# An attention stage in another order: values and scaling by four heads, keys rotated like queries

## The chip, the cores and the metric

One core of a Trainium2 chip runs the whole program. The metric is the time of one execution on the device, in microseconds, as the median of several runs. The engines are TensorE (PE in the profile, its weight loads PEld), VectorE (DVE), ScalarE (ACT), GpSimd (POOL) and SyncE (SP), which issues DMAs. Each engine works through its own instructions in program order; between engines they are ordered by semaphores.

## The reference

A "macaron" block on x of 8 sequences x 256 tokens x 128 channels: half a mixture-of-experts layer, attention, and half the same mixture-of-experts layer again, each on a layer norm of x and added to x. The change touches the attention alone:

```python
q = (x @ Wq).reshape(B, T, 16, 64).transpose(0, 2, 1, 3)   # B = 8, T = 256
k = (x @ Wk).reshape(B, T, 4, 64).transpose(0, 2, 1, 3)
v = (x @ Wv).reshape(B, T, 4, 64).transpose(0, 2, 1, 3)
k, v = jnp.repeat(k, 4, axis=1), jnp.repeat(v, 4, axis=1)
def _apply_rope(x, cos, sin):
    x1, x2 = x[..., ::2], x[..., 1::2]
    return jnp.concatenate([x1 * cos - x2 * sin, x1 * sin + x2 * cos], axis=-1)
q, k = _apply_rope(q, cos, sin), _apply_rope(k, cos, sin)
att = jnp.einsum('bhtd,bhsd->bhts', q, k) / math.sqrt(64)
att = jax.nn.softmax(jnp.where(tril, att, -jnp.inf), axis=-1)
y = jnp.einsum('bhts,bhsd->bhtd', att, v).transpose(0, 2, 1, 3).reshape(B, T, 1024)
return y @ Wo
```

## The kernel before

The program is written engine by engine: each engine has its own list of instructions, and the order in these lists, with the semaphore waits in them, sets the order of all work. There is no scheduler. The three parts ffn(0), attention() and ffn(1) stand one behind the other on every engine. In the mixture-of-experts parts nothing changes.

The attention takes the eight sequences ("batches") one after the other, and in each the 16 heads as eight pairs, one pair per attention_step(b, p). All arithmetic is in float32. A pair's two heads lie in the two halves of the 128 partitions. The first batch and the last are written out, the six between them are a loop of three passes with two batches each. Work of several pairs is in flight at once. In step p of batch b:

- TensorE (L704) makes the scores of pair p (qk, L640: first 128 queries against 128 keys, then 128 queries against all 256, into one PSUM bank for each head). It then transposes the probabilities of the first head of pair p - 1 (L657, three 128x128 transposes) and, in four of the eight steps, projects queries (q_proj, L629, two products into bank 2). Then come the transposes of the inverse row sums of pair p - 2 (inverse_rows, L666), its value products (pv, L675, four products into bank 6, of which the second half of the columns holds the inverse rows), in steps 1 and 2 the projection of keys and values of the next batch (kv_proj, L616), in steps 4 and 6 the key transposes (k_transposes, L622), then the transposes of the second head of pair p - 1, and the output product of pair p - 3 (o_proj, L689).
- VectorE (L1267) takes the row maxima of both heads (row_max, L1231). The instruction that does it is given no semaphore wait here; the wait for its scores stands ahead of the operation before it, scale_y (L1221), which multiplies the value product of pair p - 2 by the inverse rows. VectorE also inverts the row sums, multiplies queries by cosines (L1190), adds the sine part (L1196), copies keys and values out of PSUM (copy_kv, L1203) and the transposed keys (copy_kT, L1210).
- ScalarE (L871) copies the transposed probabilities out of PSUM (copy_p, L859), makes the exponentials with their row sums (exps, L848: two activations a head), copies the projected queries (copy_q, L840) and the inverse rows (copy_inverse, L865).
- GpSimd (L383) multiplies the swapped query halves by the sines (L369), widens the inverse row sums to 64 columns (widen, L375) and rotates the keys (rotate_keys, L352), which lie token by token here.
- SP (L307) swaps the halves of each query head by four DMAs between buffers in SBUF.

All projections and the key transposes go through PSUM bank 2 one after the other. Each use waits until the copy of the use before it is done. A list gives their order in a batch, and use(b, name) gives the count to wait for:

```python
BODY = ("q2", "kv0", "kv1", "q3", "kT0", "q0", "kT1", "q1")
Q_STEP = {1: (0, 2), 3: (0, 3), 5: (1, 0), 7: (1, 1)}
```

## Time and profile before

| | us |
|---|---|
| median of 3 runs | 540.14 (537.82 to 540.53) |
| the profiled execution | 538.48 |
| its span, first to last instruction | 536.7 |
| TensorE busy | 447.2 (83%) |
| VectorE busy | 338.1 (63%) |
| ScalarE busy | 306.4 (57%) |
| GpSimd busy | 199.8 (37%) |

The profile is that of one execution. TensorE's matmuls are pipelined and the records of their ends are modelled, so its busy time is not a measure of its speed. By the chain of waits, which is followed back from the last instruction, 65% of the span are TensorE's. The attention stage runs from the first score product (146.48 us after the start) to some 10 us after the last (412.39). Of the 40 slices of the page, those of the stage show TensorE busy for 90% or more, and the granted clock at full speed but for the stage's beginning. A time below is in us from the start of the span; in a line the time of the start comes first, then the duration, the engine, the line of the kernel and the operation, then what ended the idle time ahead of it.

### The profile page before, as it was taken

Reading aid. Unit: us, or ns where it says so; the run is one execution under the profiler, and the core shown is the slowest. Engines: PE = TensorE matmul, PEld = TensorE weight load, DVE = VectorE, ACT = ScalarE, POOL = GpSimd, SP = SyncE. Lnnn points to the kernel's source line nnn. Section 1 sums busy time; section 2 is a strip of 40 time slices with the busy share of each in tenths; the row PEclk is TensorE's granted clock in tenths of the full one; section 3 lists DMA queues with packets and bytes.
Section 4 is the critical chain, followed back from the end, with each engine's and each line's share of the span. In section 5 each row is a group of like instructions: output and inputs, shape, how many; then the busy total and the mean of one; then the engine's idle time right before and its main releaser. Section 6 shows DMA issues by size and latency. Waiting matters only on the chain.

```text
span 536.7 us, 11191 instructions
## 1 busy us (share of the span) xinstructions
PE 447.2 (83%) x3234; PEld 312.3 (58%) x3248; DVE 338.1 (63%) x1430; ACT 306.4 (57%) x995; POOL 199.8 (37%) x250
## 2 busy tenths in 40 slices
PE   0945799985589999999999999999999665579995
PEld 0834667651356666666676766666666435467763
DVE  4798476635666565566565656656566389666662
ACT  1417443321278778787787877877888440833331
POOL 2004775003154373544644536346233000677200
PEclk9975699996589999999999999999999895579999
DMA  8933322000011011111111010110110021122102
GB/s 264 412 117 70 80 73 56 1 1 1 20 41 40 22 40 26 35 34 29 35 25 40 20 41 20 39 40 20 40 29 14 1 79 40 52 77 73 38 1 79
DMA packets 24066, 29.04 MB, mean 54 GB/s; under 512 B 7888, under 2 KB 18256, under 8 KB 23760
## 3 DMA queue, kind: packets, MB, share of 16 engines
q1 hardware_dynamic: 20800, 21.41, 14.0%
q0 software_dynamic: 3072, 6.30, 4.3%
q10 hardware_dynamic: 144, 0.76, 0.4%
q8 instruction: 20, 0.33, 0.2%
q14 instruction: 30, 0.25, 0.2%
HBM read 15.87 MB, written 4.19 MB: 37 GB/s over the span
## 4 chain that ended last, share of the span: by engine, by line
PE 65%; DVE 16%; issue 6%; ACT 5%; POOL 4%; DMA 2%; DVEq 1%; ACTq 0%; SPq 0%; POOLq 0%
PE bank L571 11%; PE bank L684 9%; PE bank L662 7%; PE bank L653 5%; PE bank L635 5%; PE bank L650 5%; PE bank L696 5%; POOL bufB L347 4%; PE bank L620 4%; PE bank L671 4%; DVE bufB L1228 3%; PE bank L558 3%; PE bank L534 2%; DVE xn L958 2%; PE bank L547 1%
## 5 line engine op out<-in xcount | busy, mean ns | idle before, releaser
L347 POOL DMA_INDIRECT bufB<-gather_table,token_u x64 | 65.6, 1026 | 97.1 <-DVE token_u L1048 78.5
L863 ACT COPY bufB<-bank 128x384 f32<-128x384 f32 x128 | 61.2, 478 | 46.5 <-PE bank L662 37.8
L1228 DVE TENSOR_TENSOR bufB<-bank,bufB 128x256 f32<-128x256 f32 x64 | 27.2, 425 | 92.3 <-PE bank L653 82.5
L381 POOL TENSOR_TENSOR inv_wide<-rinv,const 128x256 f32<-128x256 f32 x64 | 49.2, 769 | 80.8 <-DVE rinv L1219 80.8
L662 PE MATMUL bank<-const,bufC 128*128 128x128 f32 x384 | 68.7, 288 | 0.0
L571 PE MATMUL bank<-bufA,bufB 128*128 128x256 bf16 (+1 forms) x370 | 62.0, 324 | 4.8 <-issue 4.2
L372 POOL TENSOR_TENSOR bufA<-bufA,const 128x512 f32<-128x512 f32 x32 | 43.4, 1356 | 56.9 <-DMA bufA<-bufA 56.9
L856 ACT ACTIVATE bufC<-bufB,nmax 128x256 f32<-128x256 f32 x128 | 63.9, 499 | 0.0
L662 PEld LDWEIGHTS bank<-const,bufC 128*128 128x128 f32 x384 | 41.8, 141 | 34.8 <-issue 28.2
L854 ACT ACTIVATE bufC<-bufB,nmax 128x128 f32<-128x128 f32 x128 | 52.2, 408 | 11.8 <-DVE nmax L1238 11.2
L571 PEld LDWEIGHTS bank<-bufA,bufB 128*128 128x128 bf16 x384 | 37.4, 98 | 28.9 <-issue 4.3
L1238 DVE CUSTOM_DVE_ANT_0 bufB<-bank,const 128x256 f32<-128x256 f32 x128 | 53.6, 419 | 0.0
L653 PE MATMUL bank<-bufC,bufA 64*128 64x256 f32 x256 | 39.4, 385 | 0.0
L696 PE MATMUL bank<-wo,bufB 128*128 128x128 f32 x256 | 39.3, 276 | 0.0
L1235 DVE CUSTOM_DVE_ANT_0 bufB<-bank,const 128x128 f32<-128x128 f32 x128 | 35.3, 276 | 4.5 <-PE bank L653 4.3
L635 PE MATMUL bank<-xnT,wq 128*128 (+1 forms) x128 | 35.9, 406 | 1.3 <-DVE hT L1208 0.8
L696 PEld LDWEIGHTS bank<-wo,bufB 128*128 128x128 f32 x256 | 33.7, 192 | 0.3 <-issue 0.3
L671 PE MATMUL bank<-const,inv_wide 128*128 128x128 f32 x128 | 25.8, 283 | 9.6 <-DVE bufB L1228 9.6
L429 PE MATMUL bank<-const,xn 128*128 128x128 f32 x48 | 11.2, 382 | 26.9 <-DVE xn L958 26.9
L650 PE MATMUL bank<-bufC,bufA 64*128 64x128 f32 x256 | 32.1, 328 | 0.7 <-DVE nmax L1238 0.7
L1102 DVE TENSOR_TENSOR hidden<-hg,bank 64x256 f32<-64x256 f32 x32 | 13.4, 419 | 29.8 <-ACT hg L816 29.5
L684 PE MATMUL bank<-bufB,bufC 128*64 128x256 f32 (+1 forms) x256 | 28.6, 345 | 0.0
(139 smaller groups left out, 911.1 us busy)
## 6 DMA issues: line engine op xcount, KB each, us to landing
bufA<-bufA SPq DMA_DIRECT2D x128, 64.0 KB, 2.0
w_gu<-gate_up_dram SPq DMA_DIRECT2D x1, 4096.0 KB, 12.7
w_down<-down_dram SPq DMA_DIRECT2D x1, 2048.0 KB, 17.1
gather_table<-xn SPq DMA_DIRECT2D x2, 1024.0 KB, 10.9
x<-x_dram SPq DMA_DIRECT2D x4, 256.0 KB, 6.5
gather_table<-wdense SPq DMA_DIRECT2D x2, 512.0 KB, 3.8
bufB<-gather_table,token_u POOLq DMA_INDIRECT x64, 2.7
const<-shape_constants_dram ACTq DMA_DIRECT2D x1, 741.5 KB, 5.2
```

The lines of the kernel that those rows point to most:

```text
L347: nc.gpsimd.indirect_dma_start(out=rows[:, j, :], out_offset=None, in_=table, in_offset=bass.IndirectOffsetOnAxis(ap=token_u[:, j:j + 1], ...
L571: last = mm(bank[NEAR_BANK[b]][:, 0:cols.stop - cols.start], yw[:, 4 * c + q, part, :], near_onehot[:, c % 2, q, cols], start=(c == 0 and ...
L635: last = mm(bank[2][:, k * T:(k + 1) * T], wq[:, 4 * g + 2 * k:4 * g + 2 * k + 2, :].rearrange("p h d -> p (h d)"), xs, start=True, stop=True)
L650: mm(banks[k][:, 0:P], qT[halves[k], p, 0:P], kT[halves[k], slot, p // 4, 0:P], start=True, stop=True)
L653: last = mm(banks[k][:, P:3 * P], qT[halves[k], p, P:T], kT[halves[k], slot, p // 4, :], start=True, stop=True)
L662: last = nc.tensor.transpose(bank[4 + h % 2][:, t * P:(t + 1) * P], pr[:, h % 4, t * P:(t + 1) * P], ident)
L684: last = mm(o[:, 0:T] if kt == 0 else o[:, P:T], kvn[slot][:, kt, G * D + g * D:G * D + (g + 1) * D], pt[:, 0:T] if kt == 0 else pt[:, T:3 ...
L696: last = mm(bank[7][:, j * C:(j + 1) * C], yT[:, q, j * P:(j + 1) * P], wo[:, q, :], start=(q == 0 and j == 0), stop=(q == PAIR - 1 and j ...
L854: nc.scalar.activation(pr[:, r, 0:P], sm[:, k, 0:P], ACT.Exp, bias=nmax[:, k, 0:1], scale=-1.0, accum_out=sums[:, 0:1])
L856: nc.scalar.activation(pr[:, r, P:3 * P], sm[:, k, P:3 * P], ACT.Exp, bias=nmax[:, k, 1:2], scale=-1.0, accum_out=sums[:, 1:2]).then_inc(s ...
L863: nc.scalar.copy(pT[:, h % 4, :], bank[4 + h % 2][:, 0:3 * P]).then_inc(s_pt, 1)
L1238: vec.tensor_tensor_reduce(out=sm[:, k, P:3 * P], in0=s[:, P:3 * P], in1=causal, scale=-0.125, scalar=3e38, op0=ALU.add, op1=ALU.min, accu ...
```

## The change

In words:

- Keys are projected like queries, channels on the partitions (two products of 256 columns), and get the same rotation: swap by DMA, sines on GpSimd, cosines on VectorE. The key transposes, the key rotation token by token and their buffers go. Values are projected alone, both token halves into one bank.
- The copy of a projection that the swap DMAs read (raw) is made by VectorE, not by ScalarE; the cosine product reads PSUM bank 2. The sum of the two parts is made by GpSimd. The x copy goes from ScalarE to GpSimd.
- Value products, inverse rows and scale_y take two pairs (four heads) at a time, in the odd steps; scale_y and the copy of inverse rows are 512 columns wide. The inverse rows move from bank 6 to bank 2, as uses r0 to r3 of it. Both output products of a quad stand in the even step after.
- On TensorE the transposes of the first head of pair p - 1 stand ahead of the scores of pair p, where they stood behind them.
- The wait for the next scores (scores_ready) stands ahead of the last of VectorE's wide operations in a step.
- At the end of the stage the last output products stand behind the last layer-norm transposes of the first three groups.

The core of the diff:

```diff
+        BODY = ("q2", "r3", "k", "q3", "r0", "v", "q0", "r1", "q1", "r2")
+        PROJ_STEP = {0: "q2", 1: "k", 2: "q3", 3: "v", 4: "q0", 6: "q1"}
...
+            def add_sines(b, half, odd, name, k_slot, first=False, last=False):
+                r = raw_slot(odd, name, last)
+                wait(pool, s_swap[r], swaps(half, odd, name, last))
+                nc.gpsimd.tensor_tensor(q_swap[:, r, :, :], q_swap[:, r, :, :],
+                                        sin_q.unsqueeze(1).to_broadcast([P, 2, T]), ALU.mult).then_inc(s_sin, 1)
...
+                nc.gpsimd.tensor_tensor(out, out, q_swap[:, r, :, :], ALU.add).then_inc(s_rot, 1)
...
+            def inverse_rows(b, q, use_at):
+                wait(pe, s_wide, b * PAIR + (2 * q + 2))
+                wait(pe, s_pcopy, use_at)
+                for i in range(2):
+                    for j in range(TPB):
+                        last = nc.tensor.transpose(bank[2][:, (i * TPB + j) * P:(i * TPB + j + 1) * P],
...
                 def attention_step(b, p, slot, first=False, last=False, tail=False):
+                    has_t = (p >= 1 or not first) and (p < 1 or not tail)
+                    if has_t:
+                        p_transposes(b, 2 * p - 2)
                     if not tail:
-                        qk(b, p, slot, first)
-                    if (p >= 1 or not first) and (p < 1 or not tail):
-                        p_transposes(b, 2 * p - 2)
...
+                        qk(b, p, slot, first, last)
+                    q = (p - 3) // 2
+                    if p % 2 == 1 and (q >= 0 or not first):
+                        pv(b, q, slot if q >= 0 else 1 - slot)
+                    if p % 2 == 0 and (p >= 4 or not first):
+                        o_proj(b, p - 4)
+                        o_proj(b, p - 3)
+                    if has_t:
                         p_transposes(b, 2 * p - 1)
+                    if p % 2 == 1 and (q >= 0 or not first):
+                        inverse_rows(b, q, TAIL_R3 if tail else use(b, f"r{q % 4}", last=last))
+                    if not tail and p in PROJ_STEP and (not last or PROJ_STEP[p] in ("q2", "q3")):
+                        project(b, PROJ_STEP[p], first, last)
...
+                def copy_inverse(b, q, use_at):
+                    wait(act, s_proj, use_at + 1)
+                    wait(act, s_y, b * QUAD + (q - 1))
+                    nc.scalar.copy(inv_rows[:, q % 2, :], bank[2][:, :]).then_inc(s_pcopy, 1)
...
+                    exps(b, 2 * p)
                     if not before_first:
                         copy_p(b, 2 * p - 1)
+                    q = (p - 3) // 2
+                    if p % 2 == 1 and (q >= 0 or not first):
+                        copy_inverse(b, q, use(b, f"r{q % 4}", last=last))
+                    exps(b, 2 * p + 1)
...
+                def copy_and_cosines(b, odd, name, k_slot, first=False, last=False, next_scores=None):
...
+                    vec.tensor_copy(q_raw[:, r, :, :].rearrange("p k t -> p (k t)"), bank[2][:, :]).then_inc(s_raw, 1)
+                    scores_ready(next_scores)
...
+                    vec.tensor_tensor(out, bank[2][:, :].rearrange("p (k t) -> p k t", t=T),
+                                      cos_q.unsqueeze(1).to_broadcast([P, 2, T]), ALU.mult).then_inc(s_pcopy, 1)
...
+                    if p % 2 == 1 and (q >= 0 or not first):
+                        scale_y(b, q, use(b, f"r{q % 4}", last=last), upcoming if name is None else None)
+                    if name == "v":
+                        copy_v(b, 1 - odd, upcoming)
+                    elif name is not None:
+                        copy_and_cosines(b, odd, name, 1 - odd, first, last, upcoming)
+                    elif p % 2 == 0:
+                        scores_ready(upcoming)
```

How the instructions stand at three places of the loop, before and now. First TensorE from the end of step 1 into step 2, before: L662 are transposes of probabilities, L696 the output product, L650 and L653 score products.

```order
L662 MATMUL bank5<-const,bufC 128x128 [waits pT,exp]
L662 MATMUL bank5<-const,bufC 128x128 x2
L696 MATMUL bank7<-wo,bufB 128x128 [waits yT]
L696 MATMUL bank7<-wo,bufB 128x128
L260 REGISTER_ALU
L260 REGISTER_ALU [waits q_rotated]
L650 MATMUL bank0<-bufC,bufA 128x128 [waits row_max]
L650 MATMUL bank1<-bufC,bufA 128x128
L653 MATMUL bank0<-bufC,bufA 128x256
L653 MATMUL bank1<-bufC,bufA 128x256
L662 MATMUL bank4<-const,bufC 128x128 [waits pT,exp]
L662 MATMUL bank4<-const,bufC 128x128 x2
```

The same place now: L698 are the inverse transposes, L652 the key projection, L688 transposes of probabilities, L676 and L679 score products.

```order
L698 MATMUL bank2<-const,bufC 128x128 [waits projection_copied]
L698 MATMUL bank2<-const,bufC 128x128 x3
L253 REGISTER_ALU
L652 ISA [waits projection_copied]
L652 MATMUL bank2<-xnT,wkv 128x256 x2
L253 REGISTER_ALU
L688 MATMUL bank4<-const,bufC 128x128 [waits pT,exp]
L688 MATMUL bank4<-const,bufC 128x128 x2
L253 REGISTER_ALU
L676 MATMUL bank0<-bufC,bufA 128x128 [waits row_max,rotated]
L676 MATMUL bank1<-bufC,bufA 128x128
L679 MATMUL bank0<-bufC,bufA 128x256
```

The transposes that wait for the exponentials (exp, into bank 4) now stand ahead of the scores, and between the inverse transposes and the projection into the same bank nothing is left but the wait for the copy (projection_copied). TensorE in step 6 behind its scores, before: L671 are the inverse transposes, L684 value products.

```order
L653 MATMUL bank0<-bufC,bufA 128x256
L653 MATMUL bank1<-bufC,bufA 128x256
L662 MATMUL bank4<-const,bufC 128x128 [waits pT,exp]
L662 MATMUL bank4<-const,bufC 128x128 x2
L260 REGISTER_ALU
L671 MATMUL bank6<-const,inv_wide 128x128 [waits yT,inverse_widened]
L671 MATMUL bank6<-const,inv_wide 128x128
L684 MATMUL bank6<-bufB,bufC 64x256 [waits pT]
```

And now, with L724 the output products:

```order
L679 MATMUL bank0<-bufC,bufA 128x256
L679 MATMUL bank1<-bufC,bufA 128x256
L253 REGISTER_ALU
L724 MATMUL bank7<-wo,bufB 128x128 [waits yT]
L724 MATMUL bank7<-wo,bufB 128x128
L724 MATMUL bank7<-wo,bufB 128x128 [waits yT]
L724 MATMUL bank7<-wo,bufB 128x128
L253 REGISTER_ALU
L688 MATMUL bank5<-const,bufC 128x128 [waits pT,exp]
L688 MATMUL bank5<-const,bufC 128x128 x2
```

Ahead of the instruction that waits for yT, which scale_y writes, the transposes stood; now nothing does. VectorE from the end of step 5 into step 6, before: L1228 is scale_y, L1235 and L1238 are row maxima.

```order
L260 ISA [waits scores_psum,inverse_rows,y_psum]
L1228 TENSOR_TENSOR bufB<-bank6,bufB 128x256 [waits exp]
L1235 ISA bufB,nmax<-bank0,const 128x128
L1235 ISA nmax 128x1
L1238 ISA bufB,nmax<-bank0,const 128x256
```

And now, with L1229 scale_y, L1237 and L1240 row maxima:

```order
L253 REGISTER_ALU [waits y_psum]
L253 REGISTER_ALU [waits projection_copied]
L253 ISA [waits scores_psum]
L1229 TENSOR_TENSOR bufB<-bank6,bufB 128x512 [waits exp]
L1237 ISA bufB,nmax<-bank0,const 128x128
L1237 ISA nmax 128x1
L1240 ISA bufB,nmax<-bank0,const 128x256
```

The wait for the next scores stands ahead of scale_y as before, and scale_y has twice the columns.

## Rows read from the trace of the kernel before

**Rows 1.** Busy by stretch: length, busy us (and instructions) by engine, granted clock, DMA share, GB/s.

```profile
146.48:179.33 32.85, 30.72 (x212) 20.73 (x211) 19.31 (x88) 25.80 (x86) 15.56 (x21) 0.90 0.14 33
179.33:385.21 205.88, 196.75 (x1490) 136.13 (x1489) 124.64 (x558) 160.52 (x559) 99.36 (x132) 1.00 0.13 32
385.21:412.39 27.18, 25.61 (x205) 17.72 (x204) 18.35 (x95) 22.61 (x80) 8.73 (x10) 1.00 0.13 30
```

**Rows 2.** In order of time, a step without projection (start, duration, engine, line, idle before).

```profile
399.35 1.02 DVE L1200 TENSOR_TENSOR bufA<-bufA 128x512 f32<-128x512 f32 x1
...
400.73 0.48 ACT L863 COPY bufB<-bank 128x384 f32<-128x384 f32 x1 [0.20 <-PE bank L662]
...
401.06 0.30 PEld L650 LDWEIGHTS bank<-bufC,bufA 64*128 64x128 f32 x4
...
401.10 0.38 ACT L869 COPY bufB<-bank 128x256 f32<-128x256 f32 x1
...
401.39 0.60 PE L653 MATMUL bank<-bufC,bufA 64*128 64x256 f32 x4
...
401.92 0.55 PE L662 MATMUL bank<-const,bufC 128*128 128x128 f32 x3
...
402.21 0.42 DVE L1228 TENSOR_TENSOR bufB<-bank,bufB 128x256 f32<-128x256 f32 x1 [0.89 <-PE bank L653]
...
402.55 0.28 DVE L1235 CUSTOM_DVE_ANT_0 bufB<-bank,const 128x128 f32<-128x128 f32 x1
402.75 0.20 PEld L671 LDWEIGHTS bank<-const,inv_wide 128*128 128x128 f32 x2 [0.52 <-issue]
...
403.12 0.87 PE L684 MATMUL bank<-bufB,bufC 128*64 128x256 f32 x8
...
403.22 0.40 ACT L854 ACTIVATE bufC<-bufB,nmax 128x128 f32<-128x128 f32 x1 [0.23 <-DVE nmax L1238]
...
403.92 0.31 PEld L662 LDWEIGHTS bank<-const,bufC 128*128 128x128 f32 x3 [0.17 <-issue]
...
404.19 0.53 PEld L696 LDWEIGHTS bank<-wo,bufB 128*128 128x128 f32 x4
...
404.84 0.30 PEld L650 LDWEIGHTS bank<-bufC,bufA 64*128 64x128 f32 x4
```

**Rows 3.** In order of time, step 1 of batch 1, around the key and value projection.

```profile
185.11 0.66 DVE L1200 TENSOR_TENSOR bufA<-bufA 128x512 f32<-128x512 f32 x1
185.14 0.41 ACT L854 ACTIVATE bufC<-bufB,nmax 128x128 f32<-128x128 f32 x1
...
186.03 0.56 ACT L845 COPY bufA<-bank 128x512 f32<-128x512 f32 x1
...
186.65 0.30 PEld L620 LDWEIGHTS bank<-wkv,xb 128*128 128x128 f32 x2 [0.56 <-ACT bufA L845]
```

**Rows 4.** Groups by shape, batches 1 to 6: busy us, mean ns, idle before.

```profile
L372 POOL TENSOR_TENSOR bufA<-bufA,const 128x512 f32<-128x512 f32 x24 | 33.2, 1385 | 31.8 <-DMA bufA<-bufA 31.8
...
L1208 DVE COPY hT<-bank 128x512 f32<-128x512 f32 x6 | 4.2, 692 | 6.8 <-PE bank L620 6.8
```

**Rows 5.** In order of time, a transpose that waits for its exponentials.

```profile
169.20 0.40 ACT L854 ACTIVATE bufC<-bufB,nmax 128x128 f32<-128x128 f32 x1 [0.23 <-DVE nmax L1238]
...
170.26 0.31 PEld L662 LDWEIGHTS bank<-const,bufC 128*128 128x128 f32 x3 [0.17 <-ACT bufC L856]
```

**Rows 6.** In order of time, a query projection without a wait behind it.

```profile
176.42 1.03 PE L635 MATMUL bank<-xnT,wq 128*128 128x256 f32 x4
...
177.29 0.38 PE L671 MATMUL bank<-const,inv_wide 128*128 128x128 f32 x2
```

**Rows 7.** In order of time, a sine product on GpSimd behind its swap.

```profile
182.73 1.27 POOL L372 TENSOR_TENSOR bufA<-bufA,const 128x512 f32<-128x512 f32 x1 [4.29 <-DMA bufA<-bufA]
```

**Rows 8.** Busy by stretch, two stretches of the second expert stage.

```profile
460.00:477.00 17.00, 11.61 (x85) 9.21 (x86) 9.30 (x39) 10.05 (x49) 13.12 (x13) 0.50 0.28 77
477.00:490.00 13.00, 11.37 (x98) 8.73 (x99) 10.13 (x25) 5.86 (x12) 9.96 (x10) 0.99 0.27 75
```

More of the change, by code:

```diff
@@ L383, in attention_batch, with copy_x @@
[L383 to L384 removed]
+                nc.gpsimd.tensor_tensor(inv_wide[:, q, p % 2, :, :, :], inverse, one, ALU.mult).then_inc(s_wide, 1)
+            def copy_x(b):
+                src = xnT[:, b * T:(b + 1) * T] if isinstance(b, int) else xnT[:, bass.ds(b * T, T)]
+                nc.gpsimd.tensor_copy(xb[:, :], src).then_inc(s_xb, 1)
+            def attention_batch(b, half, odd, last=False, first=False):
                 if not first:
[L386 to L387 removed]
+                    widen(b, -1, 0)
```

404 lines of the change are left out of this document (171 added, 233 removed).

## The prediction

> **What bounds the kernel now.** I read the busy table by stretches first. The attention stage is cut at the first score product of batch 0, of batch 1, of batch 7 and of the last step: 32.85, 205.88 and 27.18 us, TensorE busy some 95% at full clock in the last two [rows 1]. Batches 1 to 6 thus take 205.88 / 6 = 34.31 us each, or 4.29 us for each of the eight steps (one pair of heads a step). That looks like a TensorE limit, but busy time there is modelled, so I read one step without a projection in order of time [rows 2].
>
> I set time zero, called S, where a step's score products end: 401.39 + 0.60 = 401.99. Then: scale_y, which stands behind a wait for these scores, starts at S + 0.22 (402.21); the row maxima follow 0.34 later (402.55); the next product that depends on scale_y, the inverse transposes L671, loads at S + 0.76 (402.75), though the transposes before them were through at about 402.25 (three, 0.11 apart, from 401.92). So TensorE stands some 0.50 us, and then runs without a gap to the next scores (404.84). The step takes 404.84 - 401.06 = 3.78 us, and its ring is scores, scale_y, inverse transposes, value products, transposes, output product, scores. A step with a projection of queries fills the gap. The second kind of stall is in step 1 [rows 3]: the key and value projection loads only at 186.65, right behind ScalarE's copy out of the same bank (186.03 + 0.56), which itself stood behind the exponentials of that step (from 185.14). So what bounds the stage is the order of waits in rings; TensorE's own work is 3.78 - 0.50 = 3.28 us a step plus projections.
>
> **The change part by part.** *1. The ring of a plain step.* Now the transposes of a head pair's first head stand ahead of the next scores. They wait for the exponentials of the scores just made, so a new ring closes within one step: scores, VectorE's operation, row maxima, exponentials, transposes, scores. Its terms: S to VectorE 0.22 [rows 2]. Then one 512-wide operation (cosines, v copy or scale_y), which carries the wait for the scores and so always runs between scores and row maxima, where a 256-wide one ran: the trace has no multiplication of this width out of PSUM; the nearest row is the copy of the same width out of the same bank, 0.69 [rows 4], less the 0.08 by which a following operation overlaps (402.21 + 0.42 against 402.55): 0.61. Bounds: 0.34 (the 256-wide scale_y) and 0.94 (a 512-wide addition L1200 of 1.02, beside which GpSimd worked) [rows 2]. Row maxima to exponentials 0.67 (402.55 to 403.22). Exponentials to a transpose that waits for them 1.06 (169.20 to 170.26) [rows 5]. Transposes to the score products' load: the group takes 0.55, and at a change of tile shape the next load starts 0.07 before the group before it ends (403.12 + 0.87 against 403.92), so 0.48. Load to S: 401.06 to 401.99, 0.93. Sum 0.22 + 0.61 + 0.67 + 1.06 + 0.48 + 0.93 = 3.97 us, against 3.78 before; it holds in steps 2, 4, 5 and 7. TensorE's other work (about 2.2 us of it between S and the transposes) hides in it.
> For that multiplication the Trainium skill (VectorE: DVE Perf Modes, section "The TRN2 errata — SBUF-src ops pay a fixed extra latency per instruction") states 120 cycles plus the width out of PSUM and 58 plus the width out of SBUF at 0.96 GHz; by it the operation would take an estimated 0.66 us and the ring 3.94. The trace's form of this width out of SBUF takes 0.66 (185.11) and the PSUM copy 0.69 [rows 3, 4], half the page's difference; by the page the time below would come out some 2 us lower.
>
> *2. Scaling by four heads.* In steps 5 and 7 no projection is left on VectorE, so scale_y itself waits for the next scores, and the two output products of steps 6 and 0, which TensorE now reaches right after these scores, wait for it: S + 0.22 + 0.69 + 0.12 (402.63 to 402.75) = S + 1.03. From there eight products 0.11 apart (0.94 with the first), three transposes 0.33, a query projection 0.87 (176.42 to 177.29) [rows 6], to the next transposes at S + 3.17; then 0.42 and 0.93 to S' = 4.52 us.
>
> *3. Projections behind ScalarE's copy.* Inverse rows and projections now share bank 2. In steps 1 and 3 the inverse transposes are followed at once by the projection of keys and of values, which must wait until ScalarE has copied the inverse rows. ScalarE reaches this copy late: exponentials start at S + 0.22 + 0.61 + 0.67 = 1.50, take 0.89 (185.14 to 186.03) [rows 3], the copy of transposed probabilities 0.37 (400.73 to 401.10) [rows 2], the inverse copy of 512 columns 0.56 and 0.06 to the load [rows 3]: S + 3.38. TensorE has nothing else in its order from about S + 2.2 on (two value products of 0.75, transposes 0.28, inverse transposes 0.45). Then projection 0.87, transposes and scores 0.42 + 0.93: 5.60 us.
>
> *4. What goes.* The key transposes (four 128-wide products a batch), three changes of tile shape in two steps (eight become five, 0.09 us each as I estimate from the loads of 404.19 to 404.84), copy_q and the x copy on ScalarE, the key rotation on GpSimd. All shorten work that the rings hide, so I cost them at nothing. If the rings were not there, TensorE's floor would be 8 x (3.28 - 0.14) + 6 x 0.87 = 30.3 us a batch.
>
> *5. What GpSimd and SP get.* Five sine products and five additions of 512 columns a batch, 1.27 each (the product's row [rows 7], mean 1.39 [rows 4]; bounds 0.56, ScalarE's copy of this width, and 2.8, twice the mean), and five swaps instead of four. From raw copy to rotated: wait for the swap (4.29 in that row), 1.27, 1.27: some 7 us, 8.5 with the upper bound, and widenings queued behind it. Each rotated block is used four steps or more after its projection, over 16 us: hidden. GpSimd is busy for 99.36 / 6 = 16.6 us a batch now [rows 1], and 10 x 1.27 come in the place of 4 x 1.39 and the key rotation: it stays well under 36.
>
> *Sum.* A batch: 4 x 3.97 + 2 x 4.52 + 2 x 5.60 = 36.12 us, against 34.31: +1.81, for six batches +10.9. Batch 7 has neither keys nor values to project: 2 x 4.52 + 4 x 3.97 + 3.55 (one step in which nothing stands before the row maxima, so TensorE's own order decides) = 28.5 against 27.18, +1.3. Batch 0 starts at half clock (0.90 of it granted on average) [rows 1]; without value work in its first steps I take 2 x 4.4 + 4 x 3.97 + 4.52 + 5.60 = 34.8 against 32.85, +2. Prologue: key transposes go, three rotations come: 0 (an estimate, -1.5 to +2). Tail: the last output products come after the last normalised group, but ScalarE's root earlier: +1 (an estimate, -1 to +3). The profiled execution took 538.48 us (the median of the runs is 1.7 higher): 538.5 + 10.9 + 1.3 + 2 + 1 = 553.7, **say 553.5**.
>
> **The rivals.** *A, faster: the stalls of parts 2 and 3 don't come*, because ScalarE, relieved of 3.0 us a batch (four query copies of 0.56 and eight inverse copies of 0.38 against four of 0.56 [rows 2, 3]), takes the inverse copy before the exponentials matter. Then a batch is 8 x 3.97 = 31.8, 2.5 less than now, some 18 us in all: 521. For it: ScalarE is 78% busy [rows 1]. Against: the order on ScalarE is fixed, and the same stall is there in step 1 [rows 3]. It decides where the two stalls of part 3 fall below 0.7 us each.
> *B, no change*: the 512-wide operation nearer to its lower bound, 0.34, takes 0.27 from each step, 2.2 a batch: some 537 to 541. Against: the 0.69 row.
> *C, slower still: the clock.* TensorE's work becomes 30.3 of 36.1 us, 84%, with gaps of 1.1 and 1.3 us. In the expert stage it ran at half clock with 68% busy, and at 0.99 with 87% [rows 8]; 84% lies nearer the latter. One batch of eight at half clock adds 30.3 less the 5.8 it idles: +25, 579. The Trainium skill (TensorE: Matmul & The Clock Gate, Part 1) says that the gate is shut by default and activity opens it; the rows agree that the less busy stage has the lower level.
> *D, slower: GpSimd falls behind.* If additions cost twice their row, the widenings and rotations miss some steps: 565. Against: 16 us of room.
>
> **How the numbers follow.** The likeliest, 553.5, has 0.78 (its own range 548 to 560); A 0.08, B 0.05, C 0.06, D 0.03. Range 540 to 563: it leaves out A and C and a little of D, and B is at its edge. 0.5% (2.7 us) is what a measurement here can tell from no change: faster 0.09, same 0.05, slower 0.86.
>
> **What would show it.** Right: batches of about 36.1 us; steps 1 and 3 the longest, near 5.6, with the projections' loads released by ScalarE's inverse copy; output products of steps 6 and 0 released by scale_y; transposes released by the exponentials in the other steps; row maxima always behind a 512-wide operation of about 0.69. Wrong: plain steps well under 3.9 us, a projection that follows the inverse transposes without a gap, a TensorE stall on the rotated keys or queries, or a granted clock under 1.00 between batches 1 and 7.

## The result, and the profile after

The changed kernel takes 552.7 us (median of 4 runs, 551.88 to 554.14), the kernel before 539.92 beside it: a ratio of 1.025, with a 95% interval of 1.022 to 1.028. It is 12.8 us slower; 553.5 was forecast. The profiled execution has a span of 550.4 us against 536.7, so the traces have to account for 13.7 us.

Busy time by stretch, in the kernel after; columns as in [rows 1]. The cuts stand again at the first score product of batch 0, of batch 1, of batch 7 and of the last step:

```profile
146.15:179.09 32.94, 29.32 (x210) 20.09 (x209) 19.66 (x86) 20.88 (x78) 17.16 (x18) 0.95 0.21 49
179.09:393.63 214.54, 187.96 (x1489) 137.44 (x1489) 120.35 (x528) 138.75 (x505) 106.93 (x114) 1.00 0.16 37
393.63:421.50 27.87, 23.92 (x199) 17.53 (x198) 16.95 (x90) 20.62 (x75) 11.80 (x13) 1.00 0.09 21
```

Beside [rows 1], TensorE works less in batches 1 to 6 (187.96 against 196.75 us) and so do VectorE (120.35 against 124.64) and ScalarE (138.75 against 160.52), and still the stretch is 8.66 us longer at the same clock of 1.00: the loss is waiting. A batch takes 214.54 / 6 = 35.76 us instead of 34.31. Batch 0 is 0.1 longer, batch 7 0.7, the time ahead of batch 0 0.3 shorter. From the first score product of the last step to the end it is 550.4 - 421.5 = 128.9 against 124.3 us, 4.6 longer.

A plain step of the kernel after, step 2 of batch 4, in order of time (start, duration, engine, line, operation, idle before), to be laid beside [rows 2]:

```profile
296.59 0.49 PE L676 MATMUL bank<-bufC,bufA 64*128 64x128 f32 x4
...
296.92 0.60 PE L679 MATMUL bank<-bufC,bufA 64*128 64x256 f32 x4
...
297.67 0.69 DVE L1204 TENSOR_TENSOR bufC<-bank,const 128x512 f32<-128x512 f32 x1 [0.52 <-PE bank L679]
298.28 0.28 DVE L1237 CUSTOM_DVE_ANT_0 bufB<-bank,const 128x128 f32<-128x128 f32 x1
...
298.95 0.40 ACT L869 ACTIVATE bufC<-bufB,nmax 128x128 f32<-128x128 f32 x1 [1.77 <-PE bank L688]
...
299.98 0.31 PEld L688 LDWEIGHTS bank<-const,bufC 128*128 128x128 f32 x3 [0.59 <-ACT bufC L871]
...
300.46 0.30 PEld L676 LDWEIGHTS bank<-bufC,bufA 64*128 64x128 f32 x4 [0.17 <-issue]
```

The scores end at S = 297.52. VectorE, idle for 0.52 us, starts the 512-wide cosines (L1204) 0.15 later; the row maxima follow after 0.61, the exponentials after another 0.67, and the transposes (L688), for which TensorE stands, 1.03 later. The next scores load 0.48 behind them. The exponentials' row names TensorE's transposes, but the ones for which its code waits there are those of four heads earlier, long done; what it waits for is the row maxima. Step length 300.46 - 296.59 = 3.87 us.

The two other kinds of step, in order of time, both in batch 4: the output products of step 0 behind the scaling, the keys' and the values' projections behind ScalarE's inverse copy (the place of [rows 3]):

```profile
287.51 0.69 DVE L1229 TENSOR_TENSOR bufB<-bank,bufB 128x512 f32<-128x512 f32 x1 [2.08 <-PE bank L679]
...
288.25 0.97 PEld L724 LDWEIGHTS bank<-wo,bufB 128*128 128x128 f32 x8 [1.30 <-DVE bufB L1229]
...
293.55 0.60 PE L698 MATMUL bank<-const,bufC 128*128 128x128 f32 x4
...
294.48 0.58 ACT L884 COPY bufB<-bank 128x512 f32<-128x512 f32 x1
...
295.21 1.13 PE L652 MATMUL bank<-xnT,wkv 128*128 x4 [1.05 <-ACT bufB L884]
```

TensorE stands 1.05 us ahead of the key projection, 0.90 ahead of the output products.

### The profile page after: what moved, and what is told of

Its sections match the earlier page's. It is cut to its first block, busy times and chain, and to the rows that moved or that the text cites. A ratio compares the mean times of both kernels' runs of the same rounds, so it can differ in the third digit from the quotient of the medians.

```text
span 550.4 us, 10927 instructions
## 1 busy us (share of the span) xinstructions
PE 438.8 (80%) x3248; PEld 315.6 (57%) x3248; DVE 332.9 (60%) x1390; ACT 277.6 (50%) x923; POOL 211.6 (38%) x226
## 3 DMA queue, kind: packets, MB, share of 16 engines
HBM read 15.87 MB, written 4.19 MB: 36 GB/s over the span
## 4 chain that ended last, share of the span: by engine, by line
PE 53%; DVE 20%; issue 10%; ACT 8%; POOL 4%; DMA 2%; DVEq 1%; ACTq 0%; SPq 0%; POOLq 0%
PE bank L593 11%; PE bank L688 7%; PE bank L724 6%; PE bank L679 5%; PE bank L676 5%; PE bank L652 5%; POOL bufB L361 4%; ACT bufC L871 3%; PE bank L580 2%; DVE bufB L1229 2%; PE bank L556 2%; PE bank L712 2%; DVE xn L963 2%; DVE bufB L1240 2%; PE bank L643 2%
## 5 line engine op out<-in xcount | busy, mean ns | idle before, releaser
L393 POOL TENSOR_TENSOR bufC<-rinv,const 128x256 f32<-128x256 f32 x64 | 39.2, 612 | 97.7 <-DVE rinv L1222 97.7
L377 POOL TENSOR_TENSOR bufA<-bufA,const 128x512 f32<-128x512 f32 x40 | 51.0, 1274 | 55.0 <-DMA bufA<-bufA 55.0
L688 PE MATMUL bank<-const,bufC 128*128 128x128 f32 x384 | 66.6, 282 | 5.0 <-ACT bufC L871 4.0
L593 PE MATMUL bank<-bufA,bufB 128*128 128x512 bf16 (+1 forms) x384 | 65.0, 326 | 3.9 <-issue 3.9
L878 ACT COPY bufB<-bank 128x384 f32<-128x384 f32 x128 | 59.6, 465 | 10.9 <-PE bank L688 10.9
L688 PEld LDWEIGHTS bank<-const,bufC 128*128 128x128 f32 x384 | 43.7, 141 | 24.6 <-ACT bufC L871 13.7
L1229 DVE TENSOR_TENSOR bufB<-bank,bufB 128x512 f32<-128x512 f32 x32 | 22.1, 692 | 55.3 <-PE bank L679 31.6
L1240 DVE CUSTOM_DVE_ANT_0 bufB<-bank,const 128x256 f32<-128x256 f32 x128 | 53.7, 420 | 0.0
L724 PE MATMUL bank<-wo,bufB 128*128 128x128 f32 x256 | 37.8, 292 | 16.7 <-DVE bufB L1229 16.7
L1201 DVE COPY bufA<-bank 128x512 f32<-128x512 f32 x40 | 27.6, 691 | 37.1 <-PE bank L652 35.8
L712 PE MATMUL bank<-bufB,hT 128*64 128x256 f32 (+1 forms) x512 | 50.0, 339 | 0.0
L724 PEld LDWEIGHTS bank<-wo,bufB 128*128 128x128 f32 x256 | 31.8, 196 | 28.0 <-DVE bufB L1229 23.7
L712 PEld LDWEIGHTS bank<-bufB,hT 128*64 128x64 f32 x512 | 32.4, 139 | 20.3 <-issue 6.4
L383 POOL TENSOR_TENSOR bufA<-bufA 128x512 f32<-128x512 f32 x32 | 40.6, 1270 | 4.5 <-POOL bufA L377 3.9
L679 PE MATMUL bank<-bufC,bufA 64*128 64x256 f32 x256 | 38.9, 381 | 0.0
L1237 DVE CUSTOM_DVE_ANT_0 bufB<-bank,const 128x128 f32<-128x128 f32 x128 | 34.8, 272 | 3.3 <-PE bank L679 3.3
L652 PE MATMUL bank<-xnT,wq 128*128 (+1 forms) x128 | 35.9, 406 | 1.1 <-DVE hT L1211 0.8
```

The costliest lines, as they stand in the source:

```text
L377: nc.gpsimd.tensor_tensor(q_swap[:, r, :, :], q_swap[:, r, :, :], sin_q.unsqueeze(1).to_broadcast([P, 2, T]), ALU.mult).then_inc(s_sin, 1)
L593: last = mm(bank[NEAR_BANK[b]][:, 0:cols.stop - cols.start], yw[:, 4 * c + q, part, :], near_onehot[:, c % 2, q, cols], start=(c == 0 and ...
L652: last = mm(bank[2][:, k * T:(k + 1) * T], w[:, k * P:(k + 1) * P], xs, start=True, stop=True)
L679: last_mm = mm(banks[k][:, P:3 * P], qT[halves[k], p, P:T], kT[halves[k], slot, p // 4, :], start=True, stop=True)
L688: last = nc.tensor.transpose(bank[4 + h % 2][:, t * P:(t + 1) * P], pr[:, h % 4, t * P:(t + 1) * P], ident)
L712: last = mm(o if kt == 0 else o[:, P:T], v[:, slot, kt, g * D:(g + 1) * D], pt[:, 0:T] if kt == 0 else pt[:, T:3 * P], start=(kt == 0), st ...
```

## The experiments

All edits are to the changed kernel unless it says "before". The table gives medians (before was 538.6 to 539.0 beside the runs) and the eight steps of batch 4 in each trace, from first score product to first score product; it is what most verdicts rest on.

| kernel | us | steps 0 to 7 of batch 4 | batch |
|---|---|---|---|
| before | 538.8 | 3.75 5.44 4.62 4.14 3.93 4.14 4.03 4.14 | 34.20 |
| after | 552.7 | 4.44 5.73 3.87 5.63 3.87 3.88 4.44 3.95 | 35.80 |
| 1: transposes behind the scores | 537.0 | 4.11 5.59 3.42 5.51 3.42 3.70 4.11 3.70 | 33.55 |
| 2: inverse copy earlier | 548.8 | 4.44 5.45 3.88 5.35 3.88 3.88 4.44 3.95 | 35.25 |
| 3: wait behind the wide operation | 527.2 | 3.75 5.44 3.47 5.35 3.47 3.55 3.75 3.55 | 32.33 |
| 4: tail order | 549.0 | as after | 35.80 |
| 5: edits 1, 2, 3, 4 | 528.8 | 3.75 5.59 3.42 5.50 3.42 3.70 3.75 3.70 | 32.84 |
| 6: edits 2, 3, 4 | 523.9 | 3.75 5.45 3.46 5.36 3.46 3.55 3.75 3.55 | 32.33 |
| 10: 6 and inverse transposes first | 515.7 | 3.47 5.12 3.47 5.03 3.47 3.55 3.46 3.55 | 31.10 |
| 7: before, transposes ahead | 556.3 | 4.08 5.76 4.95 4.19 4.26 4.19 4.36 4.19 | 35.97 |
| 11: before, wait behind scaling | 530.0 | 3.28 5.20 4.18 4.14 3.50 4.14 3.49 4.14 | 32.08 |
| 12: 7 and 11 | 540.0 | 3.42 5.51 4.18 4.19 3.50 4.19 3.49 4.19 | 32.66 |

**1. The order of the transposes.**

```diff
                     has_t = (p >= 1 or not first) and (p < 1 or not tail)
-                    if has_t:
-                        p_transposes(b, 2 * p - 2)
                     if not tail:
                         qk(b, p, slot, first, last)
+                    if has_t:
+                        p_transposes(b, 2 * p - 2)
```

> The changed kernel with one edit: in each step of the attention the transposes of the first head's exponentials stand behind the step's scores again, as in the kernel before; everything else of the change stays. Theory (the ring: the scores' end holds the wide VectorE operation back, that the row maxima, these the exponentials, and these the transposes that stand ahead of the next scores): the ring no longer closes within one step, so steps without an output product fall from 3.87 to TensorE's own work of about 3.4 to 3.5 us, steps 0 and 6 from 4.43 to about 4.2, steps 1 and 3, which still wait for the inverse copy, from 5.7 to about 5.2; a batch 32.4 us instead of 35.8, and the whole about 529 us (525 to 535), faster than the kernel before. Rival 1 (VectorE's added copies and 512-wide operations are the cost as work, not as a place in a ring): under 0.3 us a batch changes, 550 to 553. Rival 2 (the new order was worth what it cost before, the steps wait for something else): slower than the changed kernel, over 553.

Measured 537.0 us, ratio to before 0.9965 (0.9942 to 0.9987). The ring is shown: plain steps fall to 3.42, and 15.7 us come back, more than the whole loss. With the old order of the transposes the rest of the change is thus some 2 us faster than the kernel before. The size was missed by 8 us (529 expected). Steps with value products stop at 3.70, and in step 1 the key projection's stall is only shorter by 0.28, 0.77 us instead of 1.05:

```profile
285.58 0.58 ACT L884 COPY bufB<-bank 128x512 f32<-128x512 f32 x1
...
286.31 1.12 PE L652 MATMUL bank<-xnT,wkv 128*128 x4 [0.77 <-ACT bufB L884]
```

**2. ScalarE's order.**

```diff
-                    if not before_first:
-                        copy_p(b, 2 * p - 1)
                     q = (p - 3) // 2
                     if p % 2 == 1 and (q >= 0 or not first):
                         copy_inverse(b, q, use(b, f"r{q % 4}", last=last))
+                    if not before_first:
+                        copy_p(b, 2 * p - 1)
```

> The changed kernel with one edit: on ScalarE the copy of the widened inverse stands ahead of the second head's copy of transposed exponentials instead of behind it. Theory: in steps 1 and 3 the projection of keys or values waits for that copy, so it starts some 0.3 to 0.4 us sooner and these two steps go from 5.73 and 5.63 to about 5.35 and 5.25; the other steps stay at 3.87 and 4.43. 0.7 us a batch over seven batches, about 548 us (546 to 550). Rival (the projection of steps 1 and 3 waits for the bank through another reader, or the time goes back into the later exponentials): 552 to 554, steps 1 and 3 as they were.

Measured 548.8 (548.61 to 549.07): as the theory has it. Steps 1 and 3 go to 5.45 and 5.35, 0.28 less each, not 0.37, and the stall ahead of the projection is 0.77 again.

**3. Where the wait for the scores stands.** On VectorE, in the three helpers, here for the scaling:

```diff
                     wait(dve, s_pcopy, use_at + 1)
-                    scores_ready(next_scores)
                     vec.tensor_tensor(yT[:, 2 * q % 4:2 * q % 4 + 2, :], ...
...
                         .then_inc(s_y, 1)
+                    scores_ready(next_scores)      # its last line is now: vec.memset(tick[:, :], 0.0)
```

> The changed kernel with one edit: on VectorE the wait for the next scores no longer stands ahead of the last 512-wide operation of a step (cosines, value copy or scaling) but behind it, on a memset of one element per row that is added for it, ahead of the next row maxima. Theory: the wide operation then runs while TensorE still works on the scores, 0.61 us leave the ring and about 0.06 come in for the memset; plain steps go from 3.87 to about 3.45, steps 0 and 6 (whose output products wait for the scaling at 1.03 us behind the scores) from 4.43 to about 3.6, steps 1 and 3 from 5.7 to about 5.1; a batch about 31.5 us instead of 35.8, the whole about 522 us (517 to 530). Rival 1 (VectorE's work is the bound, so it doesn't matter where the wait stands): within 1 us of 552.7. Rival 2 (the scores end so late that the wide operation finds its data later still, through its bank): half the gain at most, 537 to 545.

Measured 527.2 (525.85 to 527.67), ratio 0.978 (0.976 to 0.980): 25.5 us less than the changed kernel, with all of its work and one memset a step more. The beginning of step 1 of batch 4, in order of time:

```profile
277.95 0.60 PE L680 MATMUL bank<-bufC,bufA 64*128 64x256 f32 x4
278.11 0.68 DVE L1204 TENSOR_TENSOR bufA<-bank,const 128x512 f32<-128x512 f32 x1
278.48 1.28 PEld L713 LDWEIGHTS bank<-bufB,hT 128*64 128x64 f32 x16 [0.33 <-ACT bufB L879]
...
278.75 0.06 DVE L1219 MEMSET tick<- 128x1 f32 x1
278.79 0.29 DVE L1239 CUSTOM_DVE_ANT_0 bufB<-bank,const 128x128 f32<-128x128 f32 x1
```

The cosines now start while the scores are made (278.11, the scores end at 278.55), and the row maxima start 0.24 behind the scores' end instead of 0.76. Plain steps take 3.47 and 3.55, in these TensorE waits for no other engine. Steps 0 and 6 take 3.75, as their output products still wait 0.22 us for the scaling. Steps 1 and 3 fell less than the theory said (5.44 and 5.35, not 5.1).

**4. The tail.**

```diff
-                ln_transposes(2, 1)
-                pe.wait_ge(s_pcopy, TAIL_R3 + 1)
-                ln_transposes(2, 2)
                 attention_step(B, 2, B % 2, tail=True)
+                ln_transposes(2, 1)
+                pe.wait_ge(s_pcopy, TAIL_R3 + 1)
+                ln_transposes(2, 2)
```

> The changed kernel with one edit behind the last step: the last batch's last two output products stand ahead of the second and third group of transposes of the next normalisation instead of behind both. Theory: of the 4.6 us by which the stretch from the last scores to the end is longer than in the kernel before, about 2.9 are the two groups of transposes that now stand ahead of the output products (1.8 and 1.1); they go, and the whole is about 550 us (549 to 551). Rival (the stretch is longer since the clock is at its lower level for longer, whatever stands where): within 0.5 us of 552.7, the output products at half clock as before. A second rival: the transposes moved behind delay the router by as much as the output products gain: also no change, but with the second statistics over 2 us earlier.

Measured 549.0 (548.65 to 549.34), 3.7 less. Of the tail's 4.6 us, the profiled execution shows 2.85 gone (547.2 - 421.15 = 126.05 from the last step's start). The kernel after, then this one, in order of time:

```profile
439.76 0.72 PEld L451 LDWEIGHTS bank<-const,xn 128*128 128x128 f32 x4 [0.67 <-issue]
...
440.67 1.92 PE L724 MATMUL bank<-wo,bufB 128*128 128x128 f32 x8
...
442.62 0.42 DVE L1248 TENSOR_TENSOR x<-x,bank 128x256 f32<-128x256 f32 x1 [2.98 <-PE bank L724]
```

```profile
437.24 1.16 PE L724 MATMUL bank<-wo,bufB 128*128 128x128 f32 x8 [1.47 <-DVE bufB L1229]
...
439.15 0.41 DVE L1248 TENSOR_TENSOR x<-x,bank 128x256 f32<-128x256 f32 x1
439.59 0.87 DVE L942 BATCH_NORM_STATS2 stats<-x 128x6 f32<-128x128 f32 x4
```

Counted from the last step's start, the addition comes 442.62 - 421.50 = 21.12 us on in the first and 439.15 - 421.15 = 18.00 in the second. Part of it is that the products take 1.16 us, as in the steps, and not 1.92: the granted clock is 0.50 around them in the kernel after (440.6 to 442.7) and 1.00 here (437.0 to 439.2). The second rival is out: what the transposes lost, the router did not pay for.

**5 and 6. The edits together.**

> The changed kernel with all four edits of the runs before: transposes of the first head behind the scores, inverse copy ahead of the second copy on ScalarE, the wait for the next scores behind VectorE's 512-wide operation, and the last output products ahead of the later transposes in the tail. Theory: with the wait behind the wide operation the ring with the transposes ahead is already shorter than TensorE's work in a step, so putting the transposes back gives nothing more, and may cost where they stood in for a wait: 515 to 519 us, the same as the next run without that edit, within 2 us. Rival (the two edits add, since each took its own part out of the same wait): the 15.7 us of the first edit come on top, near 505.

> The changed kernel with three edits: inverse copy ahead of the second copy on ScalarE, the wait for the next scores behind VectorE's 512-wide operation, and the last output products ahead of the later transposes in the tail; the transposes of the first head stay ahead of the scores. Theory (the three work in different places, two rings and the tail, so they add): 527.2 less 3.7 for the tail, less 0.45 in each of steps 1 and 3, where TensorE stood 0.78 us for ScalarE's copy, some 6 us over seven batches: 517 to 519 us, faster than both kernels. Rival (in steps 1 and 3 the inverse copy then only waits for the inverse transposes, which TensorE itself does late): 522 to 524.

Measured 528.8 (525.39 to 530.15) and 523.9 (522.89 to 525.8), where the theories had 515 to 519 and 517 to 519. The gains of the two edits on the ring (runs 1 and 3) do not add in the fifth run, and its order costs against the sixth: with the wait moved, putting the transposes back gains 0.04 in steps 2 and 4 and loses 0.15 in those with value products, 0.5 a batch. In the sixth run the rival held: the tail's part came (527.2 less 523.9 is 3.3 us), the copy's did not, as these rows of its step 1 show, in order of time:

```profile
313.10 0.60 PE L699 MATMUL bank<-const,bufC 128*128 128x128 f32 x4
313.74 0.58 ACT L885 COPY bufB<-bank 128x512 f32<-128x512 f32 x1 [0.50 <-PE bank L699]
...
314.48 1.13 PE L653 MATMUL bank<-xnT,wkv 128*128 x4 [0.78 <-ACT bufB L885]
```

ScalarE itself now waits for TensorE's inverse transposes (L699). The 0.78 us (0.67 in step 3) is the trip through the one bank, and no order on ScalarE shortens it; work on TensorE can fill it.

**7. The order alone, in the kernel before**: p_transposes(b, 2 * p - 2) ahead of qk, as the first diff read backwards.

> The kernel before with one part of the change alone: the transposes of the first head's exponentials stand ahead of the step's scores. Value products and scaling stay by two heads, key projection, copies and rotation stay as they were. Theory: there the inverse transposes wait for scaling 0.76 us behind the scores, and the transposes no longer fill that wait, so the four steps without a projection of queries go from 3.78 to about 4.1 to 4.2 us; the other four, where the query projection fills it, stay. 1.2 to 1.7 us a batch, 8 to 12 over all: 547 to 551 us. Rival 1 (the order alone, through the ring scores, scaling, row maxima, exponentials, transposes, scores, with a 256-wide operation in it, 3.70 us, still under 3.78): within 1 us of the kernel before, and the change's loss comes from the 512-wide operation alone. Rival 2 (all of the loss is the order): 553 or more.

Measured 556.3 (554.72 to 556.92), 17.5 us slower than before; the second rival's number. The mechanism is the theory's: TensorE stands for a scaling that waits for the scores, and has nothing left to put there (beside [rows 2], where the stand was 0.50):

```profile
416.94 0.43 DVE L1228 TENSOR_TENSOR bufB<-bank,bufB 128x256 f32<-128x256 f32 x1 [0.93 <-ACT bufC L856]
...
417.51 0.41 PE L671 MATMUL bank<-const,inv_wide 128*128 128x128 f32 x2 [0.79 <-DVE bufB L1228]
```

The scaling's row (L1228) names ScalarE's exponentials (L856) as what came last. VectorE's code waits for them at the same place, and they end within 0.05 us of the scores; the scaling starts 0.22 behind the scores' end, as in [rows 2], so this run does not tell the two waits apart. Both belong to the wait that edit 3 moves.

The four steps without a query projection (0, 2, 4, 6) take 0.33 more each, as expected, but step 1 takes 0.32 more too and the others 0.05, 1.77 in batch 4. Batch 0, not counted in the theory, takes 36.11 against 32.85.

**9 and 8. More work off the path.**

```diff
                     row_max(b, 2 * p + 1)
+                    twice = cos_q.unsqueeze(1).to_broadcast([P, 2, T])
+                    vec.tensor_tensor(spare[:, p % 2, :, :], twice, twice, ALU.mult)
```

> The changed kernel with one added operation a step on VectorE: a 512-wide product of two constants into an unused tile, behind the second row maxima, where VectorE waits for the next projection or scaling in nearly every step; nothing reads it. Theory (VectorE's work is not the bound, only what stands between the scores and the row maxima): some 64 operations of about 0.7 us, 40 to 65 us more busy time, and the time changes by under 1 us; steps as in the changed kernel. Rival (VectorE's copies and wider work are the cost): 0.3 us a step or more, over 570.

> The changed kernel with one added operation for every rotated block on GpSimd: a 512-wide product of two constants into an unused tile, between the sine product and the addition; nothing reads it. Theory (GpSimd and the swaps are off the path with room of several steps): 37 operations of about 1.3 us, some 45 us more busy time on GpSimd, and the time changes by under 1 us. Rival (the additions on GpSimd hold back the rotated blocks or the widenings queued behind them): the inverse transposes then wait for the widenings, some 1 us in steps 3 and 5, over 560.

Measured 551.8 (551.61 to 551.96) and 554.2 (552.47 to 555.29). Batches 1 to 6, by stretch, with 30% more work on VectorE in the ninth and 26% more on GpSimd in the eighth, stand where they stood (after: 214.54):

```profile
178.72:393.27 214.55, 187.95 (x1489) 137.44 (x1489) 155.96 (x576) 138.75 (x505) 117.67 (x114) 1.00 0.16 37
```

```profile
180.35:394.86 214.51, 187.96 (x1490) 137.39 (x1489) 120.31 (x528) 138.74 (x505) 135.17 (x144) 1.00 0.16 37
```

The additions on GpSimd and the copies on VectorE cost nothing there. The median of the eighth run is 1.5 over that of the changed kernel, a little more than the theory's 1. In its trace batch 0 is 0.9 longer (33.82): in step 1 TensorE stands 0.55 us for a rotated block (GpSimd's addition, L386), and the projection of step 3 waits for ScalarE's inverse copy 1.21 us instead of 0.94.

**10. A version that beats both.** The three edits, and on TensorE:

```diff
+                    if p % 2 == 1 and (q >= 0 or not first):
+                        inverse_rows(b, q, TAIL_R3 if tail else use(b, f"r{q % 4}", last=last))
                     if has_t:
                         p_transposes(b, 2 * p - 1)
-                    if p % 2 == 1 and (q >= 0 or not first):
-                        inverse_rows(b, q, TAIL_R3 if tail else use(b, f"r{q % 4}", last=last))
```

> The kernel with the three edits and one more: on TensorE the inverse transposes stand ahead of the second head's transposes instead of behind them. Theory (in steps 1 and 3 the trip from inverse transposes through ScalarE's copy back to the projection in the same bank leaves TensorE 0.78 us without work, and ScalarE's order no longer matters there): three transposes, about 0.4 us, fill part of it, steps 1 and 3 go from 5.45 and 5.35 to about 5.0 and 4.9; 0.9 us a batch, 523.8 to about 518 us (516 to 520). Rival (the stall is the exponentials' and the copy only comes when ScalarE is free): steps 1 and 3 stay within 0.1, 523 to 525. A second rival (the second head's transposes, and what follows them on ScalarE, then come late for the value products): steps 0, 2, 4 and 6 grow, 524 or more.

Measured 515.7 (514.19 to 516.21), ratio to before 0.956 (0.953 to 0.959), 37 us less than the changed kernel. In order of time, the scaling and the output products at the start of batch 5 in the sixth run, and then in this one, with the key projection of its step 1:

```profile
306.54 0.49 PE L677 MATMUL bank<-bufC,bufA 64*128 64x128 f32 x4
...
306.94 0.69 DVE L1230 TENSOR_TENSOR bufB<-bank,bufB 128x512 f32<-128x512 f32 x1 [1.53 <-ACT bufB L885]
...
307.69 0.97 PEld L725 LDWEIGHTS bank<-wo,bufB 128*128 128x128 f32 x8 [0.62 <-DVE bufB L1230]
```

```profile
301.36 0.49 PE L677 MATMUL bank<-bufC,bufA 64*128 64x128 f32 x4
...
301.43 0.69 DVE L1230 TENSOR_TENSOR bufB<-bank,bufB 128x512 f32<-128x512 f32 x1 [1.20 <-ACT bufB L885]
...
302.21 0.97 PEld L725 LDWEIGHTS bank<-wo,bufB 128*128 128x128 f32 x8 [0.33 <-DVE bufB L1230]
...
308.97 1.13 PE L653 MATMUL bank<-xnT,wkv 128*128 x4 [0.45 <-ACT bufB L885]
```

The stall ahead of the projection falls from 0.78 to 0.45, somewhat less than the theory has it. What it did not say: steps 0 and 6 of batch 4 fall from 3.75 to 3.47, since the inverse rows, and with them the scaling, come earlier too (0.07 behind the first score products instead of 0.40), and the output products wait for it 0.3 us less. (Step 0 of batch 5 itself keeps its 3.86 us, as the turn of VectorE's loop falls into it.)

**11 and 12. The same wait in the kernel before.** Edit 3 in its scale_y, without the rest of the change, and with the order of run 7.

> The kernel before with none of the change, and one edit: VectorE's wait for the next scores stands behind the scaling instead of ahead of it, on a memset of one element per row ahead of the row maxima. Theory (a wait ahead of an operation that doesn't need it costs in the kernel before too): the inverse transposes no longer wait for a scaling that waits for the scores, so the steps without a projection of queries fall from 3.78 to about 3.3 us, steps 0, 4, 6 and half of step 2 of each batch; about 2 us a batch, 525 us (522 to 530). Then some 13 of the 23 us between before and the best version so far come from this wait, and about 10 from the change's staging with the order of the copies. Rival (the scaling has another late condition, its inverse rows): within 2 us of the kernel before.

> The kernel before with the same edit of the wait, and the first head's transposes ahead of the scores as in the changed kernel. Theory (the order of the transposes costs only where a wait stands in the same ring): the ring scores, row maxima, exponentials, transposes, scores is then 3.4 us, at TensorE's own work, so of the 17.5 us that this order cost in the kernel before under 4 are left: within 4 us of the run with the wait alone. Rival (the order costs by itself): some 17 us over that run.

Measured 530.0 (528.34 to 533.46) and 540.0 (535.65 to 542.36). In four of the six looped batches run 11 is as the theory says, 32.08 us, 2.1 under before. Two batches take 35.5, both right behind the turn of VectorE's loop. The trace is of an execution that took 533.46 us, 3.5 over the median, so these batches may cost less in others:

```profile
244.91 0.06 DVE L1231 MEMSET tick<- 128x1 f32 x1 [0.16 <-PE bank L654]
...
248.20 0.29 DVE L1237 CUSTOM_DVE_ANT_0 bufB<-bank,const 128x128 f32<-128x128 f32 x1 [3.23 <-issue]
...
248.90 0.49 PE L651 MATMUL bank<-bufC,bufA 64*128 64x128 f32 x4 [1.74 <-DVE nmax L1240]
```

In these 3.23 us VectorE waited for nothing that the profile shows; its loop's jump back lies in them. TensorE stood for the row maxima behind it. In batch 7 one step takes 5.81, where TensorE stands 1.45 us for a widening on GpSimd. Run 12 has the same two turns (37.1 and 38.0 us for those batches). Its other looped batches are 0.6 to 1.4 over run 11's and its batch 0 takes 35.4 against 31.9. So of the 17.5 us that the order cost with the wait ahead, 10 are left by the medians, more than the 4 of the theory. In the traces the order costs little in the steady batches, more in the first one (3.6) and in those behind the loop's turns (1.6 and 2.5); the two profiled executions differ by 5.7 only, so the rest of the 10 is not placed.

## Why the prediction came out so

The sign, the main mechanism and the total were right, the total partly by luck. The forecast's terms were 10.9 + 1.3 + 2 + 0 + 1 = 15.2 us (batches 1 to 6, batch 7, batch 0, the time ahead, the tail); the traces have 8.66 + 0.69 + 0.09 - 0.33 + 4.6 = 13.7. Every stretch of the attention was taken too long, and the tail too short.

- *The new ring of a plain step* (part 1): shown by runs 1 and 3, either of which opens it. It takes 0.15 + 0.61 + 0.67 + 1.03 + 0.48 + 0.93 = 3.87 us, not 3.97. Two terms were too long: the scores' end to VectorE (0.15, not 0.22) and exponentials to transposes (1.03, not 1.06). The widest bound, the 512-wide operation out of PSUM, came at 0.69 with a lead of 0.61, as taken. The trace has 0.691 as the mean of 24 of these cosine products, against 0.692 for the copy [rows 4]. Of the Trainium skill (VectorE: DVE Perf Modes, section "The TRN2 errata") the prediction drew on the table, with 0.66; the same section's formula for a float32 operation on two tensors (stated for the addition), (N + 151) / 0.96 ns, gives an estimated 0.691 and is the one with which the trace agrees.
- *Output products of steps 6 and 0* (part 2): released by scale_y as said, at S + 0.90 (288.25 less 287.35) instead of 1.03; 4.43 against 4.52 us.
- *Projections of steps 1 and 3* (part 3): released by ScalarE's copy as said, at S + 3.42 (295.21 less 291.79) against 3.38; 5.73 and 5.63 against 5.60. What the part left out is the trip through the bank itself: moving the copy ahead of its neighbour, which the part took at 0.37, gained 0.28 (run 2), and nothing more once the wait was moved (run 6 against run 3). The late copy was thus the smaller part of this stall of 1.05; the other 0.77 is the trip.
- *The sum of a batch*: 35.76 against 36.12, so batches 1 to 6 lost 8.7 us and not 10.9. Batch 7 lost 0.7, not 1.3.
- *Batch 0*, taken at +2, was 0.1. The step that failed is the 4.4 us for its first steps: without value work they take 3.90, 3.77 and 3.77. The granted clock of the batch was 0.95, not the 0.90 of before.
- *The tail*, taken at +1 with bounds of -1 and +3, was +4.6. This is the term that was mis-sized most, outside its own bounds: two groups of transposes ahead of the output products, and these at the lower clock (granted 0.50 from 440.6 to 442.7); run 4 gives 2.85 back in its trace. The other 1.8 us were not tested one by one.
- *What costs nothing* (parts 4 and 5): shown by runs 8 and 9 for GpSimd and VectorE in batches 1 to 6. TensorE's floor of 30.3 us a batch agrees with run 10: 31.10 less the two stalls of batch 4 that are left, 0.44 and 0.35, is 30.31.
- *The rivals*: stalls that don't come, a cheaper 512-wide operation and GpSimd behind are out by the rows above. The clock stayed at 1.00 from batch 1 to 7 at stalls of up to 1.05 us, so that rival did not come either.

The prediction did not ask which single edit carried the loss. The order of the transposes does, in both stagings: 15.7 us here (run 1), 17.5 in the kernel before (run 7). And it is expensive because VectorE's wait stands ahead of an operation that does not need the scores: with the wait behind it, the order costs nothing in this staging (runs 5 and 6). In the kernel before, 10 of its 17.5 us stay (run 12), so there the place of the wait is a part of the cause only. What the width of the operation, 512 instead of 256 columns, is worth in the ring by itself was not tested.

## What to carry to other kernels

Put a wait directly ahead of the instruction that needs it; where that instruction can't carry one, give the wait to a tiny operation rather than to the useful one before it. Before work is moved ahead in one engine's order, close the ring: list what it waits for within the same step, add the terms from rows, and compare the sum with the engine's own work. A trip through one PSUM bank (TensorE writes, ScalarE reads, TensorE writes again) left TensorE 0.67 to 0.78 us without work here once the reader came at once, whatever the reader's order beyond that; what helped was other work in between (run 10).

## What the runs showed of the hardware

- A loop's turn on VectorE can cost ten times more in one kernel than in another. With 267 to 285 recorded instructions in the loop's body (before, after, runs 1, 3, 6, 7, 9, 10) the branch took 0.3 us; with 301 (runs 11 and 12, by 16 added memsets) 3.0 to 3.1. ScalarE's loop of 342 turned in 0.2 in the kernel before, so the count alone does not explain it. The Trainium skill (Runtime: NRT & Kernel Launch, "Instruction fetch mechanics") says that a taken branch whose target is not in the two pages at hand must fetch that page first; the gap without any releaser looks like that, and by that rule the place of the body counts beside its length. No run moved a body alone, so this stays open.
- After the 1.74 us for which TensorE stood in run 11 its clock fell; by stretch:

```profile
243.80:248.90 5.10, 3.36 (x30) 2.35 (x29) 1.19 (x8) 1.77 (x7) 1.15 (x1) 1.00 0.24 58
248.90:255.70 6.80, 6.63 (x35) 4.46 (x36) 4.27 (x19) 4.88 (x18) 1.65 (x3) 0.75 0.09 22
```

  A granted 0.75 means that part of these 6.8 us ran at 1.2 GHz. It agrees with the Trainium skill (TensorE: Matmul & The Clock Gate, Part 1) that the throttled state is the default and activity releases it. One stall thus cost more than its length: this step takes 6.80 us, and 5.20 in the batches without the stall.
- In runs 5 and 6, which differ only in the order of scores and transposes, a step with value products takes 3.70 and 3.55 us. In the slower order TensorE changes its tile shape once more (64-row scores, 128-row transposes, 64-column value products). The Trainium skill (TensorEngine Tiling (Array Packing), "Key Properties") says that a change of tiling mode drains TensorE; that this is the 0.15 us is argued, not shown.
- VectorE and GpSimd slowed each other in run 9. The added 512-wide product of two SBUF operands took 0.85 us on VectorE (mean of 48 in batches 1 to 6). Of all 64, the two that no GpSimd instruction overlapped took 0.69, as an operation of this width out of PSUM does, and the longest took 1.44. GpSimd's widenings took 0.61 to 1.07 there (25 of the 64 over 1.0), and in the changed kernel all 64 took 0.60 to 0.62. Groups by shape in run 9:

```profile
L1280 DVE TENSOR_TENSOR spare<-const 128x512 f32<-128x512 f32 x48 | 40.7, 847 | 0.0
...
L394 POOL TENSOR_TENSOR bufC<-rinv,const 128x256 f32<-128x256 f32 x48 | 37.5, 782 | 63.5 <-DVE rinv L1223 63.5
```
